# The shift of the input's normalisation on GpSimd, and unread TensorE products at the start and ahead of the second attention layer

## What was changed

GpSimd computes the shift behind the power, in two operations. TensorE runs 32 products of a zeroed tile at the start, and 160 transposes of the identity matrix at the beginning of the second attention layer, once the feed-forward part has left that bank; nothing reads what they write. A flag that told the first layer from the last is also written in another way.

```diff
 # context
-        blank = sb("blank", [P, D])
+        blank = sb("blank", [P, D], F32R)
 ...
         @block.tensor
         def _(pe):
+            pe.wait_ge(made, 1)
+            for _ in range(32):
+                pe.matmul(bank[KC + 1][:, :], blank[:, 0:P], blank[:, :], start=True, stop=True)
             for l in range(2):
 ...
 # attention, gpsimd
-        def norm_rstd(t):
+        def norm_terms(t):
             pool.wait_ge(norm_chain, (SUB + 1) * (t + 1))
             pool.tensor_tensor(rstd[:, :], mean_var[:, :, 1], eps[:, :], ALU.add).then_inc(rstd_done, 1)
-            pool.wait_ge(rstd_done, 2 * t + 1)
+            pool.wait_ge(rstd_done, 3 * t + 1)
             pool.tensor_tensor(rstd[:, :], rstd[:, :], minus_half[:, :], ALU.pow).then_inc(rstd_done, 1)
+            pool.wait_ge(rstd_done, 3 * t + 2)
+            pool.tensor_tensor(shift[:, :], mean_var[:, :, 0], rstd[:, :], ALU.mult).then_inc(rstd_done, 1)
+            pool.wait_ge(rstd_done, 3 * t + 3)
+            pool.tensor_tensor(shift[:, :], zero[:, :], shift[:, :], ALU.subtract).then_inc(norm_ready, 1)
 ...
 # attention, vector
-        def norm_shift(t):
-            dve.wait_ge(rstd_done, 2 * t + 2)
-            dve.scalar_tensor_tensor(out=shift[:, :], in0=mean_var[:, :, 0], scalar=-1.0,
-                                     in1=rstd[:, :], op0=ALU.mult, op1=ALU.mult).then_inc(norm_ready, 1)
 ...
             weights_lo(0, wq_hl)
-            norm_shift(0)
             norm_stats(1, 1, 1)
 ...
                 if k == 4:
-                    norm_shift(1)
 ...
-                if s.has_w and (kind, a) == SHIFT:
-                    norm_shift(s.u + 2)
 ...
 # attention, tensor
         def opening():
+            if final:
+                pe.wait_ge(mlp.turn_free, mlp.ALL_TURNS)
+                for _ in range(160):
+                    pe.transpose(score_bank[1][:, 0:P], ident[:, :], ident[:, :])
             for k, (kind, a) in enumerate(OPENING):
 ...
         def step(s):
-            if mlp and not s.has_v:
+            if not final and not s.has_v:
 ...
-            a1.tensor(pe)
+            a1.tensor(pe, ml)
```

More of the change, by code:

```diff
@@ L45 @@
 Mlp = namedtuple("Mlp", "sync gpsimd scalar vector tensor first_loads first_split_hi first_split_lo "
-                        "first_hidden_lo first_up w_ready piece_done scattered_out "
+                        "first_hidden_lo first_up turn_free ALL_TURNS w_ready piece_done scattered_out "
                         "ALL_PIECES ALL_CHUNKS ALL_SCATTERED")
@@ L172, in _ @@
                 sp.dma_start(rows.rearrange("(s p) d -> p s d", p=P),
-                             blank[:, :].unsqueeze(1).to_broadcast([P, HALF // P, D])).then_inc(filled, 16)
+                             blank[:, :].bitcast(F32).unsqueeze(1).to_broadcast([P, HALF // P, D])).then_inc(filled, 16)
             for l in range(2):
@@ L186, in _ @@
         def _(pool):
-            pool.memset(blank[:, :], 0.0).then_inc(made, 1)
+            pool.memset(blank[:, :].bitcast(F32), 0.0).then_inc(made, 1)
             pool.iota(spare[:, :], pattern=[[1, HALF]], base=TOK, channel_multiplier=0).then_inc(made, 1)
@@ L345, in attention @@
         NORM = {(TURN, 5): (0,), (TURN, 6): (1,), (PV, 3): (2, 3)}
-    MEAN, SHIFT = (TURN, 1), (TURN, 3)
+    MEAN = (TURN, 1)
     def placed(table, plan):
@@ L529, in opening @@
         def opening():
-            norm_rstd(0)
-            norm_rstd(1)
+            norm_terms(0)
+            norm_terms(1)
             for i in range(SUB):
@@ L540, in step @@
             if s.has_w:
-                norm_rstd(s.u + 2)
+                norm_terms(s.u + 2)
             if final:
@@ L1466, in mlp @@
                first_split_hi=first_split_hi, first_split_lo=first_split_lo, first_hidden_lo=first_hidden_lo,
-               first_up=first_up,
+               first_up=first_up, turn_free=turn_free, ALL_TURNS=KC * LAST,
                w_ready=w_ready, piece_done=piece_done, scattered_out=scattered_out,
```

## The program it belongs to

```python
x = x + tanh(g_xattn[0]) * attention0(layernorm(x), ctx)        # 16 heads, 64 keys, masked
x = x + tanh(g_ffn[0])   * moe(layernorm(x))                    # shared + one of two experts, 512 -> 2048 -> 512
x = x + tanh(g_xattn[1]) * attention1(layernorm(x), ctx)        # the same with biases
x = x + tanh(g_ffn[1])   * last(layernorm(x))
# last(h): the attention mask has one key, so what is left of it is two layernorms of rows, times ln_g, plus ln_b
```

## Baseline

| What | Value |
|---|---|
| Time, median of 3 runs (lowest to highest) | 2269.34 us (2269.15 to 2273.23) |
| Profiled execution: own time, span | 2272.26 us, 2270.3 us |
| TensorE (PE) busy | 2145.0 us, 94% |
| VectorE (DVE) busy | 1033.0 us, 45% |
| ScalarE (ACT) busy | 903.9 us, 40% |
| GpSimd (POOL) busy | 897.5 us, 40% |
| Mean granted clock of TensorE | 0.978 of full speed |
| From 1990 to 1995 us: TensorE busy, granted clock | 3.48 us, 0.68 |

### Its profile

How to read it: one execution, slowest core, us unless ns; L and a number is a source line. 1 busy time by engine, 2 the same in 40 slices (tenths; PEclk the granted TensorE clock), 3 DMA queues, 4 the chain that set the end, 5 groups by cost and what they waited for, 6 DMA issues and landing times.

```text
span 2270.3 us, 28882 instructions
## 1 busy us (share of the span) xinstructions
PE 2145.0 (94%) x10308; PEld 1793.1 (79%) x10308; DVE 1033.0 (45%) x1695; ACT 903.9 (40%) x1341; POOL 897.5 (40%) x761
## 2 busy tenths in 40 slices
PE   4899999999999999999999999999999995899995
PEld 3788887888888888887788888888888884778884
DVE  4788886433233332332222222322222125899985
ACT  3444444423222232232444444444444443354442
POOL 1222223500000000006566565575665662376775
PEclk8899999999999999999999999999999997899998
DMA  7122241520220220204444343353443442123212
GB/s 265 60 84 80 83 141 55 171 75 1 74 74 0 74 74 0 74 31 81 133 141 144 108 148 122 121 161 108 141 153 107 136 130 88 56 61 111 70 42 74
DMA packets 112708, 218.74 MB, mean 96 GB/s; under 512 B 36457, under 2 KB 36986, under 8 KB 112381
## 3 DMA queue, kind: packets, MB, share of 16 engines
q1 hardware_dynamic: 103452, 191.03, 26.8%
q0 software_dynamic: 9184, 26.76, 3.4%
HBM read 177.88 MB, written 39.88 MB: 96 GB/s over the span
## 4 chain that ended last, share of the span: by engine, by line
PE 85%; DVE 6%; POOL 2%; issue 2%; DMA 2%; ACT 1%; SPq 0%; DVEq 0%; POOLq 0%
PE bank L119 16%; PE bank L121 16%; PE bank L120 16%; PE pair L121 11%; PE pair L120 11%; PE pair L119 11%; POOL order L1143 1%; PE bank L848 1%; PE pair L1401 1%; PE bank L793 1%; DVE a_prob_t L694 1%; DVE a_top L671 1%; DVE a_stats L648 1%; DVE a_mass L678 1%; DMA x_tiles<-x 1%
## 5 line engine op out<-in xcount | busy, mean ns | idle before, releaser
L1087 DVE TENSOR_TENSOR ml_h<-pair,ml_h 128x512 fp32r<-128x512 f32 (+1 forms) x272 | 183.8, 676 | 967.0 <-ACT pair L1235 966.9
L1235 ACT ACTIVATE ml_h<-pair,ml_b 128x512 fp32r<-128x512 f32 (+1 forms) x272 | 184.2, 677 | 874.0 <-PE pair L121 863.4
L119 PE MATMUL bank<-ml_w,ml_h 128*128 128x512 f32 x1056 | 415.0, 393 | 4.2 <-DVE ml_h L1087 4.2
L121 PE MATMUL pair<-xt,ml_w 128*128 128x512 f32 (+1 forms) x1088 | 416.6, 383 | 0.0
L119 PE MATMUL pair<-xt,ml_w 128*128 128x512 f32 (+1 forms) x1088 | 416.5, 383 | 0.0
L120 PE MATMUL pair<-xt,ml_w 128*128 128x512 f32 (+1 forms) x1088 | 416.4, 383 | 0.0
L120 PE MATMUL bank<-ml_w,ml_h 128*128 128x512 f32 x1056 | 411.8, 390 | 0.0
L121 PE MATMUL bank<-ml_w,ml_h 128*128 128x512 f32 x1056 | 411.8, 390 | 0.0
L1079 POOL TENSOR_TENSOR ml_w<-ml_stage,ml_w 128x1024 fp32r<-128x1024 f32 x160 | 384.0, 2400 | 0.0
L120 PEld LDWEIGHTS pair<-xt,ml_w 128*128 128x128 f32 x1088 | 204.6, 188 | 40.6
L119 PEld LDWEIGHTS pair<-xt,ml_w 128*128 128x128 f32 x1088 | 204.6, 188 | 40.6
(11 more groups left out here) (171 smaller groups left out, 3350.7 us busy)
## 6 DMA issues: line engine op xcount, KB each, us to landing
ml_stage<-w_all SPq DMA_DIRECT2D x160, 512.5 KB, 3.6
x_tiles<-x SPq DMA_DIRECT2D x24, 1024.0 KB, 5.9
a_res<-x SPq DMA_DIRECT2D x16, 1024.0 KB, 7.7
ml_other<-w_all SPq DMA_DIRECT2D x32, 256.5 KB, 5.9
ml_res<-x SPq DMA_DIRECT2D x8, 1024.0 KB, 5.6
x1s<-ml_res SPq DMA_DIRECT2D x8, 1024.0 KB, 4.3
x<-a_res SPq DMA_DIRECT2D x7, 1024.0 KB, 4.4
out<-a_res SPq DMA_DIRECT2D x7, 1024.0 KB, 4.4
```

What stands on the lines that cost most here:

```text
L119: pe.matmul(out, w[0], x[1], start=start, stop=False)
L121: return pe.matmul(out, w[1], x[0], start=False, stop=stop)
L1087: dve.tensor_tensor(h_hl[:, j % 2, 1, 0:n], hid_bank[j % 2][:, 0:n], h_hl[:, j % 2, 0, 0:n].bitcast(F32), ALU.subtract).then_inc(hid_ready, 1)
L1235: last = act.activation(dst, hid_bank[j % 2][:, 0:n], ACT.Relu, bias=b1[:, j:j + 1])
```

## A guess before measuring

TensorE was taken to set the pace in the second attention layer, stopping once in each step. The terms 14.5 + 1.5 + 1 + 1 - 0.35 gave about 18 us saved: 2251.5 us, range 2244 to 2261.

## On the chip

The edit saved 0.89% of the run time.

| | Before | After |
|---|---|---|
| Time, median of 4 runs (lowest to highest) | 2271.28 us (2269.15 to 2273.47) | 2251.03 us (2249.63 to 2252.36) |
| Profiled execution: own time, span | 2272.26 us, 2270.3 us | 2249.63 us, 2247.9 us |

The ratio is 0.9911, 95% interval 0.9894 to 0.9928: 20 us less, where 18 were forecast and 2251.5 us were named.

What follows compares the result with a forecast made beforehand.

Steps and rivals of the forecast that it cites:

- that term: Second attention layer's steps: no stall of VectorE's shift behind GpSimd's addition; five steps give 14 us, the sixth 0.5 us.
- the four transposes behind the stop: Second layer's steps, after TensorE stands 2.33 us: its next four transposes take 0.84 us where a full clock gives 0.44.
- GpSimd's two more operations: Second layer's steps: the shift as two operations of some 0.28 us; the extra 0.56 us is covered by 3.9 us idle.
- The products at the start: Kernel start: they fill a wait of 11.88 us; about 17 real products run 0.12 us apart, not 0.21: 1.5 us.
- The 160 transposes: Second layer's start: 17.5 us inside 19.74 us idle; some eight query products at 0.23 us, not 0.43: 1 us counted.
- the way to a slower kernel: Second layer's start: transposes at the slow clock take 37 us, delay first work by 17 us: 2275 us; slower 0.03.
- the 0.35 us: Second layer's opening: a loss of 0.35 us, subtracted from the gains.
- the feared collision: First layer's opening: shift no longer waits for VectorE's 2.29 us weight split, 1 us gained, but both engines may collide there.

Runs made afterwards that it cites:

- the products alone: The kernel before with both sets of unread products (32 at the start, 160 transposes), the shift left on VectorE: 2269.65 us, ratio 0.9987.

## Review

### Why the prediction was right

**Main cause: VectorE's small two-input operation was held off by GpSimd's large addition.** In the second attention layer of the kernel before the shift of 128x4 elements, 0.15 us elsewhere, took 4.04 us in five steps and 2.16 us in a sixth, each time until GpSimd's 4.6 us addition on the residual tile ended (here at 1990.84 us); in each of the five TensorE then stood for 2.33 us:

```profile
1986.82 4.04 DVE L659 SCALAR_TENSOR_TENSOR a_shift<-a_mean_var,a_rstd 128x4 f32<-128x4 f32 x1
```

The change makes the shift on GpSimd itself ahead of the addition, and the steps of the layer took 325.4 us instead of 343.2: 17.8 of the 22.4 us between the two profiles, where the medians differ by 20.3. Two kernels show the cause from both sides. With the shift left on VectorE and only the addition made to wait for it, the time was 2251.34 us against 2272.55 before, and the steps took 324.1 us. With the changed kernel and an unread operation of the shift's form under the addition, the time was 2267.42 us, and the steps took 343.1 us. So neither the engine that makes the shift nor the wait for the power matters, but whether a VectorE operation with both inputs in SBUF meets the addition. VectorE's operation of the same kind with its first input in PSUM (`a_qt`, 128x512) took 0.75 us under GpSimd's 4.6 us operations as well as outside them.

The Trainium skill, "SBUF — State Buffer", section "Who interferes with whom", states that a VectorE instruction with two SBUF inputs contends with a GpSimd instruction that reads SBUF, and that the ports they share are an exclusive lock. The trace agrees: the unread operation began at 1981.26 us and took 3.66 us, to the addition's end at 1984.90 (1980.34 + 4.56).

**The size of that term was set too low.** The forecast counted 14 us for five steps and 0.5 us for the sixth, by an idle time of TensorE of 2.33 us in each of the five and 0.5 us of slow clock on average. Measured between the third query groups, the five steps fell from 42.6, 41.7, 42.8, 41.7 and 41.7 us to 38.5 us each, 17.8 us in all, and the first by 1.4 us. Besides the idle 2.3 us, TensorE's busy time in a step went from 39.35 us to 38.50 where the granted clock was 1.00, and from 40.27 us where it was 0.96: behind each stop 0.9 to 1.8 us were lost, not 0.5. The forecast also read the four transposes behind the stop as 0.84 us against 0.44, but 0.84 us reaches to their modelled end; by the distance between starts they cost 0.59 us. The slow clock is part of the loss; what makes up the 0.9 us at the full clock was not separated. In the profile of the changed kernel 1.4 us of the gain went back in the last steps, at a granted clock of 0.75 from 2206 to 2211 us. The other profiles do not show that loss, and with the shift moved and no unread products the steps gave 19.6 us.

**GpSimd's two more operations were covered, as forecast.** They are 0.20 us each, the addition started 0.5 us later behind the power, and in the steps TensorE was busy for 38.5 of 38.5 us.

**The products at the start were counted at 1.5 us, and gave 0.9.** They took 10.11 us and the first group of 48 real products went through in 5.7 us (12.11 to 17.84) instead of 7.3 (11.88 to 19.21). But the next group then waited for its weights, to 18.34 us, and the stage ended 0.9 us earlier, in one pair of profiles: the three profiles without these products have stages of 42.3 to 43.6 us. With the products alone, in a profile in which the first weights came 1.87 us behind them, the clock had fallen to 0.55 and the group took 7.2 us. All the unread products together, without the shift's move, were worth 2.9 us in time, with an interval of 0.7 to 5; beyond the 0.9 us it stays open where they act.

**The 160 transposes were counted at 1 us, and gave nothing that can be seen.** They ran at the full clock (17.63 us for 160, 0.11 us each), so the way to a slower kernel, in which they overrun at the slow clock, did not come. But they end 2.71 us before the tile is normalised (by the forecast's own figures, 19.74 - 17.5, it was 2.2 us and not about 3), and the clock fell after all: from 1890 to 1895 us it was 0.66, as it was in the kernel before from 1895 to 1900 us, and in both 8 query products ran 0.43 us apart. The opening of the second layer took 39.1 us with the transposes, 39.3 without them, and 38.7 before the change, but 40.0 in another profile with the same code there as before, in which 14 query products ran at the slow clock; no gain of the transposes can be read from such differences. What does show is the 0.35 us that the forecast counted for the two operations of GpSimd: the shift was ready 3.82 us behind the start of GpSimd's first operation on the variances in the three profiles with the shift there, and 3.46 us in the three with it on VectorE.

**In the first layer's opening the feared collision came.** The forecast gave 1 us for a shift that no longer stands behind VectorE's 2.3 us weight split, and named as a doubt that GpSimd and VectorE may collide there. GpSimd's timeline of the changed kernel, and VectorE's:

```profile
51.47 0.20 POOL L503 TENSOR_TENSOR a_shift<-a_mean_var,a_rstd 128x4 f32<-128x4 f32 x1
51.75 2.32 POOL L505 TENSOR_TENSOR a_shift<-zero,a_shift 128x4 f32<-128x4 f32 x1
```

```profile
51.72 2.29 DVE L643 TENSOR_TENSOR a_wq<-a_raw,a_wq 128x2048 fp32r<-128x2048 f32 x1 [1.71 <-ACT a_wq L572]
```

The split was 0.03 us ahead, and the subtraction stood until it ended, so the shift was ready hardly earlier (0.1 us, counted from the first load of the layer). What this stage was shorter in that profile (24.2 us instead of 25.7) is the clock: its first query products ran 0.23 us apart where those before ran at 0.43; with the shift moved and no unread products they ran at 0.43 again behind the same collision, and the stage took 25.5 us. Why the clock differed is open.

**That 2251.5 us were met to 0.5 us is luck.** The forecast took 18 us from a median of 2269.34 us over 3 runs; the kernel before has 2271.28 us over 4 runs and 2272.55 over 19, so 20.3 to 21.5 us were saved. By the times, the shift's move gave 18.7 us where its terms add up to about 15, and the unread products 2.9 us where 2.5 were counted. By the stages, the steps gave some 3 us more than forecast, and the products and the openings, as far as anything can be ascribed to them, about 2.5 us less.

### What to carry to other kernels

Read the duration of a small operation against its other occurrences: the time that it is kept out of SBUF by another engine stands in the profile as its own busy time, not as a wait, and no releaser is named. When a VectorE operation with both inputs in SBUF falls under a long GpSimd operation on the critical path, order the two by a wait, or move the small one to GpSimd ahead of the long one; here one wait (2251.34 us) did as much as the move (2253.9 us). Unread products that are to keep the clock up should reach to the start of the real work: behind gaps of 0.46 and 0.59 us the real products ran at the full clock here, behind gaps of 1.87, 2.37 and 2.71 us they did not, and behind one of 2.79 us they did.

### What the hardware showed that was not expected

A VectorE operation of 0.15 us and a GpSimd operation of 0.20 us were each held for a multiple of their length (to 4.04 and 2.32 us), and which of the two engines stands is decided by about a tenth of a microsecond. In the profile of the kernel with the unread operation GpSimd's subtraction came first, at 51.33 us:

```profile
51.33 0.20 POOL L506 TENSOR_TENSOR a_shift<-zero,a_shift 128x4 f32<-128x4 f32 x1
```

```profile
51.45 2.29 DVE L644 TENSOR_TENSOR a_wq<-a_raw,a_wq 128x2048 fp32r<-128x2048 f32 x1 [1.86 <-ACT a_wq L573]
```

It took 0.20 us, and the stage to the first query group 22.0 us instead of 24.2. So in the first layer's opening the move is worth some 2 us in an execution in which GpSimd comes first, as in one of the three profiles with the shift there, and next to nothing in the others. The Trainium skill says in the same section of "SBUF — State Buffer" that issue order decides who blocks; these two profiles agree, GpSimd's subtraction 0.12 us ahead in one and 0.03 us behind in the other.

TensorE's clock did not answer alike to the same gap. Behind the 160 transposes and 2.71 us of idle time the next 16 transposes took 3.32 us in the changed kernel, at a granted clock of 0.57; in the kernel with the unread operation they took 1.97 us after 2.79 us, at 1.00:

```profile
1882.92 1.97 PE L796 MATMUL bank<-ident,x_tiles 128*128 128x128 f32 x16 [2.79 <-ACT x_tiles L579]
```
